# The first mixed rows of the convolutions, made inside the attention's last two tiles

## The chip, the cores and the metric

The kernel runs on one core of a Trainium2 chip. The metric is the time of one execution on the device in microseconds (us), and lower is better. Five engines take part, each with its own instruction queue: TensorE (PE in the profile, its weight loads PEld), VectorE (DVE), ScalarE (ACT), GpSimd (POOL) and SyncE (SP), which issues most DMAs.

## What is computed

The input is x of shape (8, 64, 64, 64), float32: 8 images, 64 channels. First comes one attention block whose sequence axis is the batch, then three residual steps of two 3x3 convolutions, then a ReLU. Cut to what matters:

```python
xn  = groupnorm8(x) * gn_g + gn_b
t   = tokens(conv1x1(xn, ciw) + cib) + pe
q, k, v = projections(layernorm(t))
z   = softmax(q @ k.T / sqrt(8)) @ v          # 8 heads, over the 8 images, at each pixel
t   = z @ wout.T + bout + t
m   = (layernorm(t) @ w1.T + b1) * gelu(t @ w2.T + b2) @ w3.T + b3
x   = conv1x1(image(m + t), cow) + cob + x
for _ in range(3):
    h = relu(conv3x3(x, w1) + b1)
    x = x + (conv3x3(h, w2) + b2) / 3
return relu(x)
```

## The kernel before

The program has three blocks, one after another, with a barrier of all engines between them: the preparation of the weights, the attention, and the convolutions (`setup_weights`, `attention_block`, `conv_steps`). All images stay in one SBUF buffer `xs`, whose 128 partitions are the 64 channels of even rows and the 64 channels of odd rows: 8 images of 32 row pairs ("slots") of 66 columns.

**Attention.** The pixels are cut into 32 tiles of two rows of all 8 images; tile t fills slot t of every image in `xs`. Each engine's `..._iteration` issues, in a fixed order written by hand, the stages of five tiles at once: stage 0 of tile t beside stage 4 of tile t-4. So in the last iterations only late stages are left. For the seam to the convolutions these are, in the order of the data: `pe_var2` (L619), `dve_var2` (L797), `pool_rstd2` (a power, L847), `act_rrep` (L726), `pe_rstd2` (L626), `dve_tn2` (L803), `pe_a` (L635), `dve_gated` (L815, two halves), `pe_out` (L649), `pe_cow` (L655), `dve_x` (L837, two halves, which write the tile's slot of `xs`). The products of the attention proper, `dve_p1` and `dve_p2` (L522, L532), multiply queries with keys and weights with values, 128x1024 elements each, four and four a tile; their buffers are `prod1` and a ring of four `qkv`, of which tile t uses number t mod 4. `pool_bias` (L738) adds the bias of queries and keys on GpSimd.

**Convolutions.** Two images at a time, 4 pairs of images times 3 steps, each with two convolutions (v = 0 from `xs`, v = 1 from `h`). Horizontally each pair of output columns is made from four products instead of six: `mixed[v][i]` holds for image i of the pair, for each slot, four rows of 32 columns. Two of them are differences of columns, one VectorE or GpSimd instruction for 8 slots (`outer`, L1136, 128x512 elements); the other two are a sum and a difference (`inner`, L1142 and L1143, 128x256 each). 8 slots are a chunk, and an image has four chunks, c = 0 to 3. TensorE multiplies 16 slots (a half q) at a time: `pe_products` (L1082) and, for the rows above and below, `pe_edges` (L1092). It waits on `inner_done[i][c]` and `outer_done[i][c]` for both chunks of the half and both images. A matmul of 128x512 in float32 shows as two in the trace. After that `act_m1`, `dve_sums`, `dve_y` gather the result, `act_hidden` makes `h`, `dve_x` adds to `xs`.

Before the first pair of images all 16 pieces of `mixed[0]` (two images, four chunks, inner and outer) are made at the start of the block: 12 by VectorE and four `inner` of image 1 by GpSimd, which first clears the border rows of the four `mixed` and of the two `h` and counts them in `zeroed`. TensorE waits for all six before its first product:

```python
        @block.tensor
        def _(pe):
            pe.wait_ge(zeroed, ZEROED)
            run(pe, pe_iteration)
```

Of the kernel before, what the change touches and what calls it, by code (L numbers as in the profile page):

```python
# [419 lines left out]
def attention_block(nc, d, top):  # L420


    with ExitStack() as ctx:  # L423
# [13 lines left out]
        qkv = [sb(f"qkv{k}", [P, B, 3 * C]) for k in range(RING)]  # L437
# [3 lines left out]
        prod1 = sb("prod1", [P, HD, S])  # L441
# [37 lines left out]
        edges_zeroed = sem("edges_zeroed")  # L479
# [329 lines left out]
        def dve_gated(dve, t, e):  # L809

            wait(dve, a_mm, 2 * t + e + 1)
            for d in range(2):
# [3 lines left out]
                                     of_half(gel, e), ALU.add, ALU.mult).then_inc(gated_done[e], 1)  # L816

# [20 lines left out]

        def pool_rstd1(pool, t):
# [172 lines left out]
def conv_steps(nc, d, top):  # L1012

    with ExitStack() as ctx:
# [16 lines left out]
        mixed = [[sb(f"mixed{v}_{i}", [P, SLOTS + 2, PRODS, DUO]) for i in range(2)] for v in range(2)]  # L1031
# [12 lines left out]
        inner_done, outer_done = of_image("inner_done", NC), of_image("outer_done", NC)  # L1044
        result_done = of_image("result_done", NW)
        ZEROED = 6
# [3 lines left out]
        def pairs(view):  # L1050

            return view.rearrange("p s (j two) -> p two s j", two=2)
# [24 lines left out]
        def pe_products(pe, g, v, q, j):  # L1077
            s0 = 1 + WIDE * q
# [54 lines left out]
        def outer(eng, v, i, c, x):  # L1133

            r = mixed[v][i][:, 1 + CHUNK * c:1 + CHUNK * (c + 1), 0:2, :].rearrange("p s two j -> p two s j")
            eng.tensor_tensor(r, pairs(x[:, :, 0:HW]), pairs(x[:, :, 2:2 + HW]), ALU.subtract).then_inc(outer_done[i][c], 1)  # L1136

        def inner(eng, v, i, c, x):

            r = mixed[v][i][:, 1 + CHUNK * c:1 + CHUNK * (c + 1), :, :]  # L1140
            even_odd = pairs(x[:, :, 1:1 + HW])
            eng.tensor_tensor(r[:, :, 2, :], even_odd[:, 0], even_odd[:, 1], ALU.add)  # L1142
            eng.tensor_tensor(r[:, :, 3, :], even_odd[:, 1], even_odd[:, 0], ALU.subtract).then_inc(inner_done[i][c], 1)  # L1143
# [197 lines left out]
        def _(pe):  # L1341
            pe.wait_ge(zeroed, ZEROED)
# [97 lines left out]
```

## Time and profile before

| what | us |
|---|---|
| median of 3 runs | 1152.56 |
| lowest and highest run | 1150.67, 1153.24 |
| the profiled execution's own time | 1151.02 |
| its span, from the first to the last instruction | 1149.2 |

In the profile, "L738" is line 738 of the kernel before. A row of the timeline gives the start, the length (of several instructions together where it ends in x2 or more), engine, line, operation, output<-input, shape, and in brackets the idle time before it with what ended it. Starts and lengths of neighbours can overlap a little, since the end of an instruction that is followed at once is drawn out by its pipeline. The row of a stretch gives for each engine the busy us and the number of instructions, then the granted TensorE clock (1.00 is full speed), the DMA share and GB/s.

### The profile page before, as it was taken

Reading aid. Unit: us, or ns where it says so; the run is one execution under the profiler, and the core shown is the slowest. Engines: PE = TensorE matmul, PEld = TensorE weight load, DVE = VectorE, ACT = ScalarE, POOL = GpSimd, SP = SyncE. Lnnn points to the kernel's source line nnn. Section 1 sums busy time; section 2 is a strip of 40 time slices with the busy share of each in tenths; the row PEclk is TensorE's granted clock in tenths of the full one; section 3 lists DMA queues with packets and bytes.
Section 4 is the critical chain, followed back from the end, with each engine's and each line's share of the span. In section 5 each row is a group of like instructions: output and inputs, shape, how many; then the busy total and the mean of one; then the engine's idle time right before and its main releaser. Section 6 shows DMA issues by size and latency. Waiting matters only on the chain. (4 is left out here: it accounts for less than half of the span.)

```text
span 1149.2 us, 20990 instructions
## 1 busy us (share of the span) xinstructions
PE 1076.2 (94%) x7238; PEld 603.5 (53%) x7238; DVE 1044.5 (91%) x1481; ACT 652.1 (57%) x1525; POOL 506.8 (44%) x416
## 2 busy tenths in 40 slices
PE   3269999999999999999978999999999999999996
PEld 3156777777877777778743333333333333333331
DVE  5459999999999999999967999999999999999996
ACT  4567889888888888888632233252233332342332
POOL 5134555445544554455314345344344444444340
PEclk9999999999999999999997999999999999999998
DMA  8110111111111111110000000030000200030003
GB/s 305 48 36 20 38 36 32 29 38 38 29 30 38 38 29 36 32 38 12 19 19 1 1 1 1 1 74 2 1 1 16 58 1 1 1 74 1 1 1 74
DMA packets 87544, 35.83 MB, mean 31 GB/s; under 512 B 70209, under 2 KB 86850, under 8 KB 86930
## 3 DMA queue, kind: packets, MB, share of 16 engines
q1 hardware_dynamic: 85634, 33.81, 11.0%
q8 instruction: 61, 1.00, 0.4%
q10 hardware_dynamic: 1040, 0.35, 0.2%
q0 software_dynamic: 768, 0.33, 0.1%
q14 instruction: 41, 0.34, 0.1%
HBM read 26.09 MB, written 8.39 MB: 30 GB/s over the span
## 5 line engine op out<-in xcount | busy, mean ns | idle before, releaser
L1082 PE MATMUL acc<-mixed,cwp 128*128 128x512 f32 x768 | 355.4, 608 | 4.4 <-DVE mixed L1143 2.9
L1100 ACT ACTIVATE y<-acc,cols 128x1024 f32<-128x1024 f32 x96 | 110.3, 1209 | 271.9 <-PE acc L1092 271.9
L1082 PEld LDWEIGHTS acc<-mixed,cwp 128*128 128x128 f32 x768 | 139.9, 191 | 218.6 <-issue 202.2
L1092 PE MATMUL acc<-mixed,cwp 64*64 64x512 f32 x1536 | 184.2, 600 | 0.0
L842 POOL TENSOR_TENSOR rstd<-var,half 128x8 f32<-128x8 f32 x32 | 80.7, 2522 | 216.8 <-DVE var L733 216.8
L522 DVE TENSOR_TENSOR prod<-qkv 128x1024 f32<-128x1024 f32 x128 | 155.6, 1219 | 7.6 <-POOL qkv L738 7.3
L532 DVE TENSOR_TENSOR prod<-attn,qkv 128x1024 f32<-128x1024 f32 x128 | 155.1, 1236 | 1.1
L1142 POOL TENSOR_TENSOR mixed<-xs 128x256 f32<-128x256 f32 x92 | 74.1, 806 | 159.9 <-DVE xs L1131 159.9
L1108 DVE TENSOR_TENSOR y<-y,acc 128x512 f32<-128x512 f32 x192 | 119.9, 681 | 18.0 <-ACT y L1100 17.8
L564 PE MATMUL cb<-consts,prod 128*128 128x128 f32 x1024 | 133.3, 279 | 0.0
L1116 DVE TENSOR_TENSOR y<-y,acc 128x512 f32<-128x512 f32 x192 | 124.4, 685 | 8.8 <-PE acc L1092 6.4
L583 PE MATMUL cb<-consts,prod 128*128 128x128 f32 x1024 | 128.2, 273 | 2.8 <-DVE prod L532 2.1
L564 PEld LDWEIGHTS cb<-consts,prod 128*128 128x128 f32 x1024 | 114.5, 145 | 18.8 <-issue 18.1
L583 PEld LDWEIGHTS cb<-consts,prod 128*128 128x128 f32 x1024 | 114.7, 141 | 4.5 <-DVE prod L532 3.4
L1092 PEld LDWEIGHTS acc<-mixed,cwp 64*64 64x64 f32 x1536 | 52.4, 132 | 122.3 <-issue 107.2
L738 POOL TENSOR_TENSOR qkv<-qkv,brep 128x1024 f32<-128x1024 f32 x32 | 106.3, 3321 | 9.0 <-ACT qkv L691 9.0
L847 POOL TENSOR_TENSOR rstd<-var,half 128x8 f32<-128x8 f32 x32 | 80.6, 2519 | 61.6 <-DVE var L797 61.6
L1123 ACT ACTIVATE h<-y 128x512 f32<-128x512 f32 x96 | 55.0, 625 | 90.4 <-DVE y L1116 89.5
L691 ACT ACTIVATE qkv<-qkv,rstd 128x192 f32<-128x192 f32 x256 | 92.1, 442 | 13.3 <-POOL rstd L842 13.1
L1142 POOL TENSOR_TENSOR mixed<-h 128x256 f32<-128x256 f32 x48 | 37.4, 779 | 133.4 <-ACT h L1123 133.4
L553 PE MATMUL q_ps<-basis,tt 64*128 64x256 f32 x512 | 76.4, 418 | 11.3 <-ACT tt L666 5.9
L1136 DVE TENSOR_TENSOR mixed<-xs 128x512 f32<-128x512 f32 x96 | 85.7, 934 | 0.8
(172 smaller groups left out, 1537.8 us busy)
## 6 DMA issues: line engine op xcount, KB each, us to landing
xs<-in_x SPq DMA_DIRECT2D x4, 2048.0 KB, 16.4
xa<-in_x SPq DMA_DIRECT2D x32, 256.0 KB, 2.7
xr<-in_x SPq DMA_DIRECT2D x64, 128.0 KB, 2.9
out_y<-xs SPq DMA_DIRECT2D x32, 256.0 KB, 4.6
cw<-in_L_conv_w POOLq DMA_DIRECT2D x2, 144.0 KB, 3.9
consts<-in_consts ACTq DMA_DIRECT2D x1, 192.0 KB
group<-in_consts SPq DMA_DIRECT2D x1, 64.0 KB
w1n<-in_L_conv_w ACTq DMA_DIRECT2D x1, 64.0 KB
```

What stands on the lines that cost most here:

```text
L522: return eng.tensor_tensor(out, q, kk, ALU.mult)
L532: return eng.tensor_tensor(out, a, v, ALU.mult)
L564: m = pe.matmul(b2[:, P * b:P * (b + 1)], prod1[:, e, P * b:P * (b + 1)], ident, start=(e == 0), stop=(e == HD - 1), is_transpose=True)
L583: m = pe.matmul(b4[:, TILE * p:TILE * (p + 1)], prod2[:, j, P * p:P * (p + 1)], ident, start=(j == 0 and p == 0), stop=(j == B - 1 and p = ...
L691: act.activation(qkv[k][:, i, :], qkv[k][:, i, :], ACT.Identity, scale=rstd1[:, i:i + 1]).then_inc(scaled_out, 1)
L738: pool.tensor_tensor(qk, qk, top["brep"][:, :].unsqueeze(1).broadcast_to([P, B, 2 * C]), ALU.add).then_inc(biased, 1)
L1082: pe.matmul(psum[PSUM_PAIR[v, q, j]][i][:, :, :], weights(v, i, j).rearrange("p n o -> p (n o)"), mixed[v][i][:, s0:s0 + WIDE, j, :], star ...
L1092: m = pe.matmul(psum[PSUM_PAIR[v, q, j]][i][out, :, :], edge_weights(v, i, j)[rows, :], mixed[v][i][rows, s0 + near:s0 + near + WIDE, j, : ...
L1100: act.activation(pairs(y[i][q][:, :, :]), m1, ACT.Identity, bias=cols[:, (6, 8)[v]:(7, 9)[v]]).then_inc(m1_out[i][q], 1)
L1108: m = dve.tensor_tensor(even_odd, even_odd, psum[PSUM_PAIR[v, q, 3]][i][:, :, :], op)
L1116: dve.tensor_tensor(even_odd, even_odd, psum[PSUM_PAIR[v, q, j]][i][:, :, :], ALU.add).then_inc(y_done[i][q][j], 1)
L1142: eng.tensor_tensor(r[:, :, 2, :], even_odd[:, 0], even_odd[:, 1], ALU.add)
```

## The change

Three quarters of the first pair's `mixed[0]` (chunks 0 to 2 of both images; 12 of the 16 pieces) are made in the attention block, in its last two iterations, beside tiles 30 and 31. The rows of these chunks come from tiles 0 to 23, which are long written then. For that `mixed[0]` becomes a view of two buffers `early` that live through the whole program. In the attention the first of them serves as `prod1` and the second as three of the four `qkv`; a piece of image 0 waits until the last tile's score transposes have read `prod1`, a piece of image 1 until tile 30's products have read `qkv`. The border rows are cleared there as well, the convolution block clears only four buffers instead of six, and TensorE now waits for `zeroed` only before the first product of v = 1.

```diff
-        qkv = [sb(f"qkv{k}", [P, B, 3 * C]) for k in range(RING)]
+        W3 = B * 3 * C
+        qkv = [top["early"][1][:, W3 * k:W3 * (k + 1)].rearrange("p (b c) -> p b c", b=B) for k in range(RING - 1)]
+        qkv += [sb(f"qkv{RING - 1}", [P, B, 3 * C])[:, :, :]]
...
-        prod1 = sb("prod1", [P, HD, S])
+        prod1 = top["early"][0][:, 0:HD * S].rearrange("p (e s) -> p e s", e=HD)
...
             dve.tensor_tensor(tn2[:, :], b2[:, :], cen2[:, :], ALU.mult).then_inc(tn2_done, 1)
+            if t == TILES - 1:
+                outer_ahead(dve, ((1, 1),))
...
                                      of_half(gel, e), ALU.add, ALU.mult).then_inc(gated_done[e], 1)
+            if t == TILES - 2 and e == 0:
+                outer_ahead(dve, ((0, 0), (0, 1), (1, 0)))
+            if t == TILES - 1 and e == 0:
+                outer_ahead(dve, ((0, 2), (1, 2)))
...
+        def free_for(eng, i):
+
+            if i == 0:
+                wait(eng, scoresT_mm, DUOS * TILES)
+            else:
+                wait(eng, p2_dve, DUOS * (TILES - 1))
+            wait(eng, edges_zeroed, 1)
+
+        def written(eng, c):
+
+            for d in range(2):
+                wait(eng, x_done[d], 8 * (c + 1))
+
+        def outer_ahead(dve, pieces):
+            for i, c in pieces:
+                free_for(dve, i)
+                written(dve, c)
+                mix_outer(dve, top["mixed_x"][i], top["outer_done"][i], c, x_piece(i, c))
...
         def pool_rstd2(pool, t):
+            if t == TILES - 2:
+                inner_ahead(pool, ((0, 0), (0, 1)))
             wait(pool, var2_done, t + 1)
             wait(pool, rrep_done, t)
             pool.tensor_tensor(rstd2[:, :], var2[:, :], top["half"][:, :], ALU.pow).then_inc(rstd2_done, 1)
+            if t == TILES - 2:
+                inner_ahead(pool, ((1, 0), (1, 1), (0, 2)))
+            if t == TILES - 1:
+                inner_ahead(pool, ((1, 2),))
...
-        ZEROED = 6
+        ZEROED = 4
+        LAST = NC - 1
...
         def pe_products(pe, g, v, q, j):
+            if g == 0 and v == 1:
+                pe.wait_ge(zeroed, ZEROED)
...
         def _(pe):
-            pe.wait_ge(zeroed, ZEROED)
             run(pe, pe_iteration)
...
-            for i, c, part in ((0, 0, inner), (0, 1, inner), (0, 0, outer), (1, 0, outer), (0, 1, outer), (1, 1, outer),
-                                (0, 2, inner), (0, 2, outer), (1, 2, outer), (0, 3, inner), (0, 3, outer), (1, 3, outer)):
+            for i, c, part in ((0, LAST, inner), (0, LAST, outer), (1, LAST, outer)):
                 mix_x(dve, -1, i, c, part)
...
-            for i, c, part in ((1, 0, inner), (1, 1, inner), (1, 2, inner), (1, 3, inner)):
+            for i, c, part in ((1, LAST, inner),):
                 mix_x(pool, -1, i, c, part)
```

`inner_ahead` does for GpSimd what `outer_ahead` does for VectorE, and clears the border rows ahead of chunk 0; `mix_outer` and `mix_inner` are the former `outer` and `inner` as functions of the program.

VectorE, from the variance of the last tile (var2 of tile 31) on; before:

```order
L797 TENSOR_SCALAR var2<-cb 128x8 [waits rstd2_done,var2_mm]
L837 SCALAR_TENSOR_TENSOR xs<-b7,cols,xr0 128x4x64 [waits cow_mm,xr_in0]
L837 SCALAR_TENSOR_TENSOR xs<-b5,cols,xr0 128x4x64 [waits cow_mm,xr_in0]
L803 TENSOR_TENSOR tn2<-cb,cen2 128x512 [waits a_mm,cen2_out,rstd2_mm]
L815 SCALAR_TENSOR_TENSOR gated<-b7,cols,gel 128x2x256 [waits gelu_out1,out_mm0,out_mm1,gelu_out0,a_mm]
L815 SCALAR_TENSOR_TENSOR gated<-b5,cols,gel 128x2x256 [waits gelu_out1,out_mm0,out_mm1,gelu_out0,a_mm]
L837 SCALAR_TENSOR_TENSOR xs<-b7,cols,xr1 128x4x64 [waits cow_mm,xr_in1]
```

and with the change, from the second half of tile 30's gate on (L1421 is an `outer` piece; early0 belongs to image 0, early1 to image 1):

```order
L819 SCALAR_TENSOR_TENSOR gated<-b5,cols,gel 128x2x256 [waits gelu_out1,out_mm0,out_mm1,gelu_out0,a_mm]
L1421 TENSOR_TENSOR early0<-xs 128x2x8x32 [waits x_done0,x_done1,edges_zeroed,scoresT_mm] x2
L1421 TENSOR_TENSOR early1<-xs 128x2x8x32 [waits x_done0,x_done1,edges_zeroed,p2_dve]
L799 TENSOR_SCALAR var2<-cb 128x8 [waits rstd2_done,var2_mm]
L845 SCALAR_TENSOR_TENSOR xs<-b7,cols,xr0 128x4x64 [waits cow_mm,xr_in0]
L845 SCALAR_TENSOR_TENSOR xs<-b5,cols,xr0 128x4x64 [waits cow_mm,xr_in0]
L805 TENSOR_TENSOR tn2<-cb,cen2 128x512 [waits a_mm,cen2_out,rstd2_mm]
L1421 TENSOR_TENSOR early1<-xs 128x2x8x32 [waits x_done0,x_done1,edges_zeroed,p2_dve]
L819 SCALAR_TENSOR_TENSOR gated<-b7,cols,gel 128x2x256 [waits gelu_out1,out_mm0,out_mm1,gelu_out0,a_mm]
L819 SCALAR_TENSOR_TENSOR gated<-b5,cols,gel 128x2x256 [waits gelu_out1,out_mm0,out_mm1,gelu_out0,a_mm]
L1421 TENSOR_TENSOR early0<-xs 128x2x8x32 [waits x_done0,x_done1,edges_zeroed,scoresT_mm]
L1421 TENSOR_TENSOR early1<-xs 128x2x8x32 [waits x_done0,x_done1,edges_zeroed,p2_dve]
```

Three pieces now stand ahead of var2 of tile 31, one between tn2 and the gate of tile 31, and two between this gate and the last write of `xs`.

GpSimd, from the power of tile 29 (the first rstd2) on; before:

```order
L847 TENSOR_TENSOR rstd2<-var2,half 128x8 [waits rrep_done,var2_done] x3
L423 UNCONDITIONAL_BRANCH
L1357 UNCONDITIONAL_BRANCH [waits barrier_Pool_Activation_PE_DVE_SP_gather]
L1362 MEMSET mixed0_0 128x2x128
L1362 MEMSET mixed1_0 128x2x128
L1363 MEMSET h0 128x32x2
L1362 MEMSET mixed0_1 128x2x128
```

and with the change (L1428 and L1429 are the two instructions of an `inner` piece, L874 clears the border rows):

```order
L887 TENSOR_TENSOR rstd2<-var2,half 128x8 [waits rrep_done,var2_done]
L874 MEMSET early0 128x2x128 [waits x_done0,x_done1,edges_zeroed,scoresT_mm]
L1428 TENSOR_TENSOR early0<-xs 128x8x32
L1429 TENSOR_TENSOR early0<-xs 128x8x32
L1428 TENSOR_TENSOR early0<-xs 128x8x32 [waits x_done0,x_done1,edges_zeroed,scoresT_mm]
L1429 TENSOR_TENSOR early0<-xs 128x8x32
L887 TENSOR_TENSOR rstd2<-var2,half 128x8 [waits rrep_done,var2_done]
L874 MEMSET early1 128x2x128 [waits x_done0,x_done1,edges_zeroed,p2_dve]
L1428 TENSOR_TENSOR early1<-xs 128x8x32
L1429 TENSOR_TENSOR early1<-xs 128x8x32
L1428 TENSOR_TENSOR early1<-xs 128x8x32 [waits x_done0,x_done1,edges_zeroed,p2_dve]
L1429 TENSOR_TENSOR early1<-xs 128x8x32
```

Two pieces stand between the powers of tiles 29 and 30; three pieces follow that of tile 30, ahead of the one of tile 31, of which the rows show the first two; one more follows that of tile 31.

TensorE, first instructions of the convolution block; before:

```order
L1340 UNCONDITIONAL_BRANCH [waits barrier_Pool_Activation_PE_DVE_SP_release]
L1082 MATMUL acc0_0<-mixed0_0,cwp0 128x512 [waits inner_done0_1,inner_done0_0,zeroed]
L1082 MATMUL acc0_1<-mixed0_1,cwp0 128x512 [waits inner_done1_1,inner_done1_0]
L1082 MATMUL acc1_0<-mixed0_0,cwp0 128x512 [waits inner_done0_1,inner_done0_0]
L1082 MATMUL acc1_1<-mixed0_1,cwp0 128x512 [waits inner_done1_1,inner_done1_0]
```

and with the change:

```order
L1379 UNCONDITIONAL_BRANCH [waits barrier_Pool_Activation_PE_DVE_SP_release]
L1127 MATMUL acc0_0<-early0,cwp0 128x512 [waits inner_done0_1,inner_done0_0]
L1127 MATMUL acc0_1<-early1,cwp0 128x512 [waits inner_done1_1,inner_done1_0]
L1127 MATMUL acc1_0<-early0,cwp0 128x512 [waits inner_done0_1,inner_done0_0]
L1127 MATMUL acc1_1<-early1,cwp0 128x512 [waits inner_done1_1,inner_done1_0]
```

The wait for `zeroed` is gone from the first product, and the four pieces that the first two products wait for are made before the barrier.

## Rows read from the trace of the kernel before

**Rows 1.** The page: span, busy time by engine, granted clock in 40 slices
```profile
span 1149.2 us, 20990 instructions
...
PE 1076.2 (94%) x7238; PEld 603.5 (53%) x7238; DVE 1044.5 (91%) x1481; ACT 652.1 (57%) x1525; POOL 506.8 (44%) x416
...
PEclk9999999999999999999997999999999999999998
```

**Rows 2.** Chain of work in order of time, 606 to 664: start, us, what
```profile
606.05 0.56 POOL mixed L1362 x2
...
611.21 8.41 PE acc L1082 x14
619.62 3.59 PE acc L1092 x32
...
656.27 7.06 PE acc L1082 x16
```

**Rows 3.** Timeline of PE and DVE at the attention's start, 43 to 46: start, us, instruction
```profile
43.87 0.35 DVE L314 TENSOR_TENSOR tcol<-pset,pet 128x2 f32<-128x2 f32 x2
...
44.76 1.13 PE L541 MATMUL q_ps<-xa,resT 64*64 64x128 f32 x16 [1.39 <-PEq L44]
```

**Rows 4.** Timeline of PE, 606 to 624
```profile
607.67 2.04 PE L1082 MATMUL acc<-mixed,cwp 128*128 128x512 f32 x2 [2.92 <-DVE mixed L1143]
611.21 8.41 PE L1082 MATMUL acc<-mixed,cwp 128*128 128x512 f32 x14 [1.50 <-POOL mixed L1143]
```

**Rows 5.** Stretches of the seam: us, busy of PE, PEld, DVE, ACT, POOL, granted clock
```profile
540.00:556.30 16.30, 16.30 (x143) 12.31 (x141) 15.87 (x22) 14.21 (x41) 8.56 (x4) 1.00 0.08 18
...
599.00:606.00 7.00, 4.22 (x20) 1.07 (x16) 2.29 (x4) 0.00 (x0) 0.00 (x0) 0.50 0.00 0
...
615.00:616.00 1.00, 1.00 (x2) 0.28 (x2) 1.00 (x4) 0.00 (x0) 0.00 (x0) 0.71 0.00 0
```

**Rows 6.** Timeline of DVE, 584 to 624
```profile
585.79 1.21 DVE L532 TENSOR_TENSOR prod<-attn,qkv 128x1024 f32<-128x1024 f32 x1
...
590.63 1.41 DVE L815 SCALAR_TENSOR_TENSOR gated<-b,cols,gel 128x512 f32<-128x512 f32 x2 [0.31 <-PE b L635]
594.25 0.17 DVE L797 TENSOR_SCALAR var<-cb 128x8 f32<-128x8 f32 x1 [2.20 <-PE cb L619]
...
597.54 0.69 DVE L803 TENSOR_TENSOR tn<-cb,cen 128x512 f32<-128x512 f32 x1 [1.72 <-PE cb L626]
600.25 1.41 DVE L815 SCALAR_TENSOR_TENSOR gated<-b,cols,gel 128x512 f32<-128x512 f32 x2 [2.02 <-PE b L635]
604.89 0.88 DVE L837 SCALAR_TENSOR_TENSOR xs<-b,cols,xr 128x256 f32<-128x256 f32 x2 [3.23 <-PE b L655]
606.09 0.42 DVE L1142 TENSOR_TENSOR mixed<-xs 128x256 f32<-128x256 f32 x1 [0.33 <-PEq L423]
...
607.44 4.17 DVE L1136 TENSOR_TENSOR mixed<-xs 128x512 f32<-128x512 f32 x4
...
622.01 2.48 DVE L1108 TENSOR_TENSOR y<-y,acc 128x512 f32<-128x512 f32 x4 [4.95 <-ACT y L1100]
```

**Rows 7.** Timeline of POOL, 570 to 607
```profile
570.79 2.56 POOL L847 TENSOR_TENSOR rstd<-var,half 128x8 f32<-128x8 f32 x1 [9.86 <-DVE var L797]
583.28 2.55 POOL L847 TENSOR_TENSOR rstd<-var,half 128x8 f32<-128x8 f32 x1 [9.94 <-DVE var L797]
594.49 1.64 POOL L847 TENSOR_TENSOR rstd<-var,half 128x8 f32<-128x8 f32 x1 [8.66 <-DVE var L797]
```

**Rows 8.** Views of single lines: duration ns min/median/max, first and last start
```profile
L738 POOL TENSOR_TENSOR qkv<-qkv,brep x32: 2341/3432/3438, 59.1 to 557.5; 128x1024 f32<-128x1024 f32 x32
...
L522 DVE TENSOR_TENSOR prod<-qkv x128: 1215/1216/1227, 61.5 to 567.0; 128x1024 f32<-128x1024 f32 x128
...
L1136 DVE TENSOR_TENSOR mixed<-xs x96: 681/1096/1117, 607.4 to 1101.5; 128x512 f32<-128x512 f32 x96
...
L1142 POOL TENSOR_TENSOR mixed<-xs x92: 607/622/1131, 607.3 to 1103.1; 128x256 f32<-128x256 f32 x92
```

More of the change, by code:

```diff
@@ L837, in dve_x, with x_piece, inner_ahead @@
             dve.scalar_tensor_tensor(x_view(t, d), x_psum(d), cols[:, 4:5], xr_view(k, d), ALU.add, ALU.add).then_inc(x_done[d], 1)
+        def x_piece(i, c):
+            return xs[:, i, 8 * c:8 * (c + 1), :]
+        def free_for(eng, i):
[12 more added lines that the diff above has]
+                mix_outer(dve, top["mixed_x"][i], top["outer_done"][i], c, x_piece(i, c))
+        def inner_ahead(pool, pieces):
+            for i, c in pieces:
+                free_for(pool, i)
+                written(pool, c)
+                if c == 0:
+                    pool.memset(top["mixed_x"][i][:, 0:SLOTS + 2:SLOTS + 1, :, :], 0.0).then_inc(pads_zeroed, 1)
+                mix_inner(pool, top["mixed_x"][i], top["inner_done"][i], c, x_piece(i, c))
         def pool_rstd1(pool, t):
@@ L1030, in conv_steps @@
         xs, cols = top["xs"], top["cols"]
-        mixed = [[sb(f"mixed{v}_{i}", [P, SLOTS + 2, PRODS, DUO]) for i in range(2)] for v in range(2)]
+        mixed = [top["mixed_x"], [sb(f"mixed_h{i}", [P, SLOTS + 2, PRODS, DUO]) for i in range(2)]]
         h = [sb(f"h{i}", [P, SLOTS, PADW]) for i in range(2)]
@@ L1133, in outer @@
         def outer(eng, v, i, c, x):
-            r = mixed[v][i][:, 1 + CHUNK * c:1 + CHUNK * (c + 1), 0:2, :].rearrange("p s two j -> p two s j")
-            eng.tensor_tensor(r, pairs(x[:, :, 0:HW]), pairs(x[:, :, 2:2 + HW]), ALU.subtract).then_inc(outer_done[i][c], 1)
+            mix_outer(eng, mixed[v][i], outer_done[i], c, x)
         def inner(eng, v, i, c, x):
[L1140 to L1143, printed above, removed]
+            mix_inner(eng, mixed[v][i], inner_done[i], c, x)
         def mix_h(eng, g, i, c, part):
@@ L1360, in _ @@
             for i in range(2):
-                for v in range(2):
-                    pool.memset(mixed[v][i][:, 0:SLOTS + 2:SLOTS + 1, :, :], 0.0).then_inc(zeroed, 1)
+                pool.memset(mixed[1][i][:, 0:SLOTS + 2:SLOTS + 1, :, :], 0.0).then_inc(zeroed, 1)
                 pool.memset(h[i][:, :, 0:PADW:PADW - 1], 0.0).then_inc(zeroed, 1)
-            for i, c, part in ((1, 0, inner), (1, 1, inner), (1, 2, inner), (1, 3, inner)):
+            for i, c, part in ((1, LAST, inner),):
                 mix_x(pool, -1, i, c, part)
@@ L1374, in _, with column_pairs, mix_outer, mix_inner @@
             sp.wait_ge(stored, STORED)
+def column_pairs(view):
+    return view.rearrange("p s (j two) -> p two s j", two=2)
+def mix_outer(eng, mixed, done, c, x):
+    r = mixed[:, 1 + 8 * c:1 + 8 * (c + 1), 0:2, :].rearrange("p s two j -> p two s j")
+    eng.tensor_tensor(r, column_pairs(x[:, :, 0:HW]), column_pairs(x[:, :, 2:2 + HW]), ALU.subtract).then_inc(done[c], 1)
+def mix_inner(eng, mixed, done, c, x):
+    r = mixed[:, 1 + 8 * c:1 + 8 * (c + 1), :, :]
+    even_odd = column_pairs(x[:, :, 1:1 + HW])
+    eng.tensor_tensor(r[:, :, 2, :], even_odd[:, 0], even_odd[:, 1], ALU.add)
+    eng.tensor_tensor(r[:, :, 3, :], even_odd[:, 1], even_odd[:, 0], ALU.subtract).then_inc(done[c], 1)
 def program(nc, d):
@@ L1386, in program @@
             "xs": sb("xs", [P, B, SLOTS, PADW]),
+            "early": [sb("early0", [P, (SLOTS + 2) * PRODS * DUO]), sb("early1", [P, 9 * 8 * C])],
         }
+        top["mixed_x"] = [buf[:, 0:(SLOTS + 2) * PRODS * DUO].rearrange("p (s j w) -> p s j w", s=SLOTS + 2, j=PRODS)
+                          for buf in top["early"]]
+        for name in ("inner_done", "outer_done"):
+            top[name] = [[ctx.enter_context(nc.semaphore(f"{name}{i}_{c}")) for c in range(4)] for i in range(2)]
         with ExitStack() as inner:
```

7 lines of the change are left out of this document (3 added, 4 removed).

## The prediction

> **What bounds the kernel now.** The page says that the core is busy nearly everywhere: TensorE 1076.2 of 1149.2 us, and its granted clock is full in every slice but the last and one near 600 us [rows 1]. So the question is where TensorE stands still, and I read the chain of waits from there. From 611.21 us to the end of the stretch shown the chain is TensorE alone, product after product, and just before it is GpSimd from 606.05 to 611.21 [rows 2]: the seam between the attention and the convolutions. Every microsecond that TensorE starts earlier there is passed on to the end, because the chain behind it is its own queue.
>
> The seam in the timelines: VectorE's last write of `xs` begins at 604.89 and ends at 605.77, then come 0.33 us of barrier, then mixing from 606.09 [rows 6]. TensorE gets one product done (two instructions) at 607.67, waits 1.50 us for GpSimd's second `inner` piece, and runs without a gap from 611.21 [rows 4]. All of this happens at the lower level of the clock: 0.50 from 599 to 606, and a mean of 0.71 between 615 and 616, which puts the rise to full speed at 615.58 (0.42 of that microsecond at 1.00, the rest at 0.50) [rows 5]. So the lower level (1.2 instead of 2.4 GHz) lasted 4.37 us into the gapless run.
>
> **The change, part by part.**
>
> *Removed from the seam.* TensorE no longer waits for `zeroed`, and all that the eight products of half q = 0 need lies ready at the barrier. When does it start? VectorE started 0.33 us after the last write [rows 6]. At the barrier ahead of the attention TensorE started at 44.76, 0.54 us after VectorE's last instruction there ended (43.87 + 0.35) [rows 3]. I take 0.54: 605.77 + 0.54 = 606.3. Bounds: 606.1, as VectorE, and 607.67, where TensorE starts now (if something other than `zeroed` holds it).
>
> *The products.* Sixteen instructions at the full clock take 7.06 us in the chain, 0.44 each; at half the clock that is 0.88 [rows 2]. Test on the seam as it is: 4.37 us / 0.88 = 5 at half clock, and 9 x 0.44 = 4.0, together 8.4 us, as the row says (8.41). With the change all 16 are in one run: 5 at half clock in 4.37 us and 11 x 0.44 = 4.85, so 9.2 us from 606.3, and the edges follow at 615.5 instead of 619.62 [rows 2]. **That is 4.1 us.** The unknown in it is the clock's rise. No row shows an earlier start, so I bound it: if the rise stayed at 615.58, 9.28 us would hold 10.5 instructions, the other 5.5 take 2.4, the edges start at 618.0 and 1.7 us are gained; if the clock were full at once, 16 x 0.44 ends at 613.4 and 6.3 us are gained. I take the value in between because it repeats what the row shows: the gapless run began 1.5 us after a busy stretch and still had 4.37 us at the lower level; with the change the gap behind the attention's last matmuls, which the last write waits for until 604.89 [rows 6], is about as long.
>
> *What remains at the start of the convolutions.* VectorE has two short instructions and two `outer`, GpSimd four clearings and one `inner`. At the dearest, four at the crowded 1.04 us (4.17 / 4 [rows 6]) after 1 us of clearing, all is done by 611.3. The second half needs it behind the edges, after 619, so it costs nothing. VectorE's next work waits for ScalarE (4.95 us at 622.01 [rows 6]) and moves with TensorE.
>
> *Added to the attention on GpSimd.* Two pieces and a clearing follow the power that ends at 573.35; the next power is due at 583.28. Three pieces and a clearing follow that power's end at 585.83; the next is due at 594.49 [rows 7]. An instruction of an `inner` piece takes 0.61 us alone and up to 1.13 beside VectorE [rows 8]: two pieces 2.4 to 4.5 us in a gap of 9.9, three 3.7 to 6.8 and a clearing of 0.3 in one of 8.7. The last piece follows the last power, when GpSimd has nothing else to do. No power is late: cost 0.
>
> *Added on VectorE.* One `outer` takes 0.68 us alone, 1.04 to 1.12 beside GpSimd's mixing [rows 6, 8]. Three stand behind the gate that ends at 592.04; var2 of the last tile starts at 594.25, where the timeline names TensorE's sums as what VectorE waited for. Three times 0.68 ends at 594.1: it fits with 0.15 us to spare, provided GpSimd is done by 592, and at 0.61 an instruction it is done near 590.6, even after waiting for the product of 585.79 to 587.0 [rows 6]. One `outer` stands behind tn2 (ends 598.23), with 2.02 us idle before the gate; two stand behind this gate (ends 601.66), with 3.23 us idle before the last write [rows 6]. They fit at either price. Cost 0, and 0.9 us if the three are crowded (592.04 + 3 x 1.04 = 595.16).
>
> *Do the added pieces slow the others?* The rows show a mutual effect: the bias addition on GpSimd takes 2.34 us at its shortest and 3.43 at the median, while VectorE's products beside it keep 1.215 to 1.227; but VectorE's `outer` goes from 0.68 to 1.10 in company [rows 8]. The Trainium skill ("SBUF — State Buffer", section "SBUF: two separate sides") describes it as an exclusive lock: GpSimd against a VectorE operation with two SBUF inputs, the first to start holds the shared port for its whole instruction and the other blocks. The trace agrees as far as it goes: 2.34 plus about one product of 1.1 is 3.43. In the stretches where GpSimd will mix, VectorE's gate, tn2 and write of `xs` read the PSUM buffers b and cb [rows 6]; the exception is a product, which at 585.79 is under way before GpSimd is free at 585.83 [rows 6, 7]. By these rows the cost is 0; with the order of the two turned round, the product would come 0.6 us late, which is priced below.
>
> *Moved buffers.* `prod1` and three of the ring lie elsewhere now. The products take the same time on all four buffers of the ring (128 of them within 0.012 us [rows 8]), so cost 0.
>
> **Sum.** 0 - 4.1 = -4.1 us. The profiled execution (1151.02 of its own, span 1149.2) would come to 1146.9. The median shown is 1.5 us above that one; on it I forecast 1152.56 - 4.1 = **1148.5 us**.
>
> **Rivals.**
> - *The clock rises sooner* after the start, since the run is no longer interrupted: up to 6.3 us, 1146.3. For it: the earlier activity of the seam comes closer to it. Against: 4.37 us after a similar gap. Chance 0.10.
> - *The clock rises no sooner than now*, so that the earlier start is spent at half speed: 1.7 us, 1150.9. For it: nothing in the trace shows what the rise hangs on. Chance 0.12.
> - *The tail of the attention is held up* because VectorE's three pieces meet GpSimd's and var2 of the last tile comes 0.9 us late; the whole chain to the last write is one of single waits, so all of it counts: -3.2, 1149.4. It is 0.6 us late (one instruction of 0.61 [rows 8]) if instead the product of 585.79 finds a piece of GpSimd in front of it: -3.5, 1149.0. Against: the order of starts in the timelines, by 0.04 us there and 0.15 us at var2. The Trainium skill ("SBUF — State Buffer", same section) would have either wait be a whole instruction of the other engine. Chance 0.07.
> - *TensorE starts late* at 607.67 for a reason that `zeroed` hides now: -2.7, 1149.9. Chance 0.05.
> - *Slower:* the moved buffers slow the attention's products. VectorE is busy 15.87 of 16.30 us a tile, 0.43 idle [rows 5]. Eight products a tile: from 0.054 us each on, it becomes the bound; at 0.08 each a tile takes 0.21 us longer, 32 tiles 6.7, and 1152.56 - 4.1 + 6.7 = 1155.2. It turns to slower from 0.07 on. Against it speaks the even time on four addresses; chance 0.03.
>
> **Numbers.** The forecast has 0.63. A measurement of this kernel tells from no change only what is over 0.2%, 2.3 us. The forecast, the sooner clock, the held tail and the late start lie beyond that (0.85), the unmoved clock within (0.12), the moved buffers on the other side (0.03). The range runs from 1145.8, the sooner clock with half a microsecond for the spread of runs (1150.67 to 1153.24), to 1150.4, the late start with the same; outside lie the unmoved clock and the slower case.
>
> **What would show it.** Right: TensorE's first product within 0.3 us of 606.3 (relative to the last write of `xs`: 0.54 us after it), sixteen instructions without a gap, five of them at half clock, edges some 4 us earlier; var2 of the last tile again right behind TensorE's sums, the last write of `xs` unmoved; the eight products of a tile at 1.22 us. Wrong: a wait on VectorE ahead of var2's own start, powers that follow a piece on GpSimd at once, a lower clock that lasts beyond 612, or tiles of more than 16.3 us.

## The result and the profile after

The changed kernel takes 1148.12 us (median of 8 runs, 1145.5 to 1149.25), against 1152.3 for the kernel before (8 runs beside them, 1150.55 to 1153.24). The ratio is 0.9965, with a 95% interval of 0.9953 to 0.9976: 4.2 us less. The forecast was 4.1 less. The profiled execution took 1145.88 of its own, with a span of 1144.1.

The chain of waits of the changed kernel at the seam, in order of time (start, us, what):

```profile
605.23 0.19 issue
605.43 8.83 PE acc L1127 x16
614.26 3.59 PE acc L1137 x32
617.85 2.34 PE acc L1127 x5
```

Before, five microseconds of GpSimd stood here, then fourteen products, and the edges at 619.62 [rows 2]. Now TensorE's own queue is the chain from the barrier on, and the edges (L1137) stand at 614.26.

TensorE's timeline there, from the last tile's first projection on:

```profile
597.95 1.42 PE L637 MATMUL b<-tn,w1T 64*128 64x512 f32 x4 [0.78 <-DVE tn L805]
600.90 1.97 PE L651 MATMUL b<-gated,w3T 128*64 128x256 f32 x8 [1.53 <-DVE gated L819]
602.80 1.13 PE L657 MATMUL b<-z,cowT 64*64 64x256 f32 x8
605.43 8.83 PE L1127 MATMUL acc<-early,cwp 128*128 128x512 f32 x16 [1.49 <-PEq L423]
```

One run of sixteen, behind one wait of 1.49 us, has taken the place of two and fourteen, behind waits of 2.92 and 1.50 us [rows 4]. VectorE's timeline, with three L1421 pieces behind the gate of tile 30 and the last write of `xs` at 604.07:

```profile
590.28 1.41 DVE L819 SCALAR_TENSOR_TENSOR gated<-b,cols,gel 128x512 f32<-128x512 f32 x2 [0.31 <-PE b L637]
591.61 1.89 DVE L1421 TENSOR_TENSOR early<-xs 128x512 f32<-128x512 f32 x3
593.90 0.17 DVE L799 TENSOR_SCALAR var<-cb 128x8 f32<-128x8 f32 x1 [0.39 <-PE cb L621]
...
600.76 1.28 DVE L1421 TENSOR_TENSOR early<-xs 128x512 f32<-128x512 f32 x2
604.07 0.88 DVE L845 SCALAR_TENSOR_TENSOR xs<-b,cols,xr 128x256 f32<-128x256 f32 x2 [2.03 <-PE b L657]
605.27 0.43 DVE L1428 TENSOR_TENSOR early<-xs 128x256 f32<-128x256 f32 x1 [0.33 <-PEq L423]
```

Each added piece lies in time in which VectorE waited before: what is left of the wait ahead of var2 is 0.39 us (2.20 before), of that ahead of the last write 2.03 (3.23 before [rows 6]), and both are still ended by TensorE. GpSimd's timeline, with two pieces between the first powers and three behind the second, of which the rows show some instructions:

```profile
572.96 0.31 POOL L874 MEMSET early<- 128x256 f32 x1
573.23 1.42 POOL L1428 TENSOR_TENSOR early<-xs 128x256 f32<-128x256 f32 x1
574.61 0.61 POOL L1429 TENSOR_TENSOR early<-xs 128x256 f32<-128x256 f32 x1
...
582.93 2.56 POOL L887 TENSOR_TENSOR rstd<-var,half 128x8 f32<-128x8 f32 x1 [6.57 <-DVE var L799]
...
589.38 0.61 POOL L1429 TENSOR_TENSOR early<-xs 128x256 f32<-128x256 f32 x1
594.14 1.66 POOL L887 TENSOR_TENSOR rstd<-var,half 128x8 f32<-128x8 f32 x1 [4.15 <-DVE var L799]
```

The powers are still released by VectorE's variance, with 6.57 and 4.15 us to spare, so no piece held one up. And the view of stretches, a tile of the attention and three at the seam (us, busy of PE, PEld, DVE, ACT, POOL, granted clock):

```profile
540.00:556.30 16.30, 16.30 (x142) 12.30 (x141) 15.87 (x22) 14.22 (x41) 8.57 (x4) 1.00 0.08 18
598.00:599.00 1.00, 1.00 (x4) 0.25 (x4) 0.50 (x1) 0.00 (x0) 0.00 (x0) 0.84 0.00 0
599.00:606.00 7.00, 3.98 (x19) 1.57 (x18) 4.21 (x9) 0.00 (x0) 0.76 (x5) 0.50 0.00 0
608.00:609.00 1.00, 1.00 (x3) 0.39 (x2) 0.00 (x0) 0.00 (x0) 0.14 (x1) 0.54 0.00 0
```

A tile of the attention takes what it took: VectorE is busy for 15.87 us in a stretch of 16.30 [rows 5], and from one bias addition of GpSimd to the next are 16.29 us in both kernels (524.94 to 541.23 before, 524.59 to 540.88 now). The clock is at 1.2 GHz from 598.7 (a mean of 0.84 in that microsecond) to 608.9 (a mean of 0.54), then full: 3.5 us of the run of sixteen at the lower level.

**Where the time went.** From 619.62 to 614.26 are 5.36 us, in three parts. The gate of tile 30 already stands 0.35 earlier (590.28 against 590.63), which is a matter of the two executions, not of the change: the bias addition of 492.38 us in the kernel before is already 0.34 earlier, long ahead of the first moved piece. From the end of that gate to the end of the last write of `xs` it is 13.26 us (591.69 to 604.95) against 13.73 (592.04 to 605.77): 0.47, of which the first projection of the last tile shows most, 1.42 us (597.95 above) where it took 1.90 before, as the clock fell later. The row of before:

```profile
598.28 1.90 PE L635 MATMUL b<-tn,w1T 64*128 64x512 f32 x4 [0.78 <-DVE tn L803]
```

And from the last write to the edges it is 9.31 (604.95 to 614.26) against 13.85: **4.54 us**. This third part is where the change acts, though the clock has a share in it too. The span is shorter by 5.1. The medians differ by 4.2; the profile is one execution of each, and the next section shows how the clock moves that.

### The profile page after: what moved, and what is told of

It is laid out like the page before. It is cut to its first block and busy times, and to the rows that moved or that the text cites. A ratio compares the mean times of both kernels' runs of the same rounds, so it can differ in the third digit from the quotient of the medians.

```text
span 1144.1 us, 21014 instructions
## 1 busy us (share of the span) xinstructions
PE 1074.3 (94%) x7238; PEld 603.3 (53%) x7238; DVE 1039.7 (91%) x1475; ACT 651.9 (57%) x1525; POOL 510.6 (45%) x422
## 5 line engine op out<-in xcount | busy, mean ns | idle before, releaser
L1127 PE MATMUL acc<-mixed_h,cwp 128*128 128x512 f32 x384 | 177.6, 605 | 0.0
L1127 PE MATMUL acc<-early,cwp 128*128 128x512 f32 x384 | 176.1, 607 | 1.5 <-PEq L423 1.5
L1428 POOL TENSOR_TENSOR early<-xs 128x256 f32<-128x256 f32 x95 | 77.0, 810 | 160.2 <-DVE xs L1176 160.2
L566 PE MATMUL cb<-consts,early 128*128 128x128 f32 x1024 | 133.6, 280 | 0.0
L585 PE MATMUL cb<-consts,prod 128*128 128x128 f32 x1024 | 128.2, 273 | 2.8 <-DVE prod L534 2.1
L566 PEld LDWEIGHTS cb<-consts,early 128*128 128x128 f32 x1024 | 114.6, 144 | 18.8 <-issue 18.1
L524 DVE TENSOR_TENSOR early<-early 128x1024 f32<-128x1024 f32 x96 | 116.6, 1219 | 7.4 <-POOL early L740 7.1
L534 DVE TENSOR_TENSOR prod<-attn,early 128x1024 f32<-128x1024 f32 x96 | 116.8, 1241 | 0.8
L585 PEld LDWEIGHTS cb<-consts,prod 128*128 128x128 f32 x1024 | 114.6, 141 | 4.5 <-DVE prod L534 3.4
L1428 POOL TENSOR_TENSOR mixed_h<-h 128x256 f32<-128x256 f32 x48 | 37.4, 780 | 134.3 <-ACT h L1168 134.3
L1137 PE MATMUL acc<-mixed_h,cwp 64*64 64x512 f32 x768 | 93.5, 602 | 0.0
L1137 PE MATMUL acc<-early,cwp 64*64 64x512 f32 x768 | 90.7, 598 | 0.0
L1421 DVE TENSOR_TENSOR early<-xs 128x512 f32<-128x512 f32 x96 | 83.7, 912 | 0.8
```

The lines of the kernel that those rows point to most:

```text
L524: return eng.tensor_tensor(out, q, kk, ALU.mult)
L534: return eng.tensor_tensor(out, a, v, ALU.mult)
L566: m = pe.matmul(b2[:, P * b:P * (b + 1)], prod1[:, e, P * b:P * (b + 1)], ident, start=(e == 0), stop=(e == HD - 1), is_transpose=True)
L585: m = pe.matmul(b4[:, TILE * p:TILE * (p + 1)], prod2[:, j, P * p:P * (p + 1)], ident, start=(j == 0 and p == 0), stop=(j == B - 1 and p = ...
L1127: pe.matmul(psum[PSUM_PAIR[v, q, j]][i][:, :, :], weights(v, i, j).rearrange("p n o -> p (n o)"), mixed[v][i][:, s0:s0 + WIDE, j, :], star ...
L1137: m = pe.matmul(psum[PSUM_PAIR[v, q, j]][i][out, :, :], edge_weights(v, i, j)[rows, :], mixed[v][i][rows, s0 + near:s0 + near + WIDE, j, : ...
```

## Experiments

Each kernel is compared with the runs of the kernel before that were taken beside it. The change once more, only the moved buffers, only GpSimd's pieces and the change with TensorE kept busy ran together (before: 1151.47, 17 runs); then the four kernels with ten matmuls that follow it (1152.34, 11 runs); then only VectorE's pieces and the wait for the cleared borders (1152.27, 15 runs).

**The change once more.** The same kernel, run anew beside the next ones.

> The changed kernel once more, as the measure for its neighbours. Theory (TensorE starts 5 us earlier at the seam, nothing is paid in the attention's tail): 4.0 us below the kernel before, about 1148.3, with runs between 1145.5 and 1149.3 as shown. Second theory (the gain is partly a matter of when the clock rises, so it differs from execution to execution): runs of one kernel differ by up to 3.7 us, and the longer ones have the lower mean granted clock.

Measured: 1146.97 us (1145.22 to 1149.43, 6 runs), ratio 0.9966 (0.9953 to 0.9978). The gain repeats. The longer executions have the lower mean clock, as the second theory said (the last section lists them). The profiled execution, one of the longer ones (1149.09), shows what the shorter one above does not. TensorE's run at the seam:

```profile
607.97 9.56 PE L1127 MATMUL acc<-early,cwp 128*128 128x512 f32 x16 [1.49 <-PEq L423]
```

Two stretches of the same execution, one far ahead of the seam and one within the run:

```profile
60.00:80.00 20.00, 13.53 (x84) 9.68 (x84) 10.17 (x11) 9.78 (x41) 6.00 (x3) 0.84 0.05 15
...
612.00:613.00 1.00, 1.00 (x2) 0.34 (x1) 0.00 (x0) 0.00 (x0) 0.00 (x0) 0.55 0.00 0
```

The start is the same 0.47 us after the last write (607.50), but the clock becomes full only at 612.9, 4.9 us into the run, which then takes 9.56 instead of 8.83. And the clock was also low in a stretch near 75 us, ahead of any moved piece (mean 0.84 from 60 to 80, with 0.50 from 74 on; the execution above and that of before have 1.00; the kernel before with ten matmuls, further down, has it too, so it is not the change's). The gate of tile 30 stands at 592.16 there, 1.9 us later. At the seam this execution gives less than the first: from the end of the gate to the end of the last write it takes 13.93 us (593.57 to 607.50; 13.73 before), and from there to the edges at 617.52 another 10.02, 3.8 us less than before instead of 4.5. So one kernel's executions differ by the clock in two places.

**Only the moved buffers.** All pieces and all clearings are back at the start of the convolutions; `prod1`, three of the ring and `mixed[0]` stay in the two `early` buffers.

```diff
-                outer_ahead(dve, ((0, 0), (0, 1), (1, 0)))
...
-                inner_ahead(pool, ((0, 0), (0, 1)))
...
-            for i, c, part in ((1, LAST, inner),):
+            for i, c, part in ((1, 0, inner), (1, 1, inner), (1, 2, inner), (1, 3, inner)):
...
+            pe.wait_ge(zeroed, ZEROED)
             run(pe, pe_iteration)
```

> The change's buffers alone: prod1, three of the qkv ring and mixed[0] share the two early buffers, but all 16 pieces are made at the start of the convolutions and TensorE waits for all clearings there, as before. Theory (buffers cost nothing, the gain is the earlier start): same time as the kernel before, 1152.3, within 1 us; TensorE's gapless run begins 5 us after the barrier; a tile takes 16.28 us. Rival (moved buffers slow the products): over 1154, products above 1.22 us.

Measured: 1152.44 us (11 runs), ratio 1.0007 (0.9999 to 1.0016). The line view of the products of queries and keys, by input buffer (duration in ns, min/median/max; `early` is moved, `qkv` is the one that stayed):

```profile
L524 DVE TENSOR_TENSOR early<-early x96: 1212/1216/1228, 61.4 to 552.2; 128x1024 f32<-128x1024 f32 x96
L524 DVE TENSOR_TENSOR early<-qkv x32: 1212/1215/1225, 106.2 to 568.1; 128x1024 f32<-128x1024 f32 x32
```

TensorE at the seam of this kernel:

```profile
609.38 2.04 PE L1113 MATMUL acc<-early,cwp 128*128 128x512 f32 x2 [2.91 <-DVE early L1418]
612.93 8.74 PE L1113 MATMUL acc<-early,cwp 128*128 128x512 f32 x14 [1.50 <-POOL early L1418]
```

The products take the same on the moved buffers as on the one that stayed, and the waits at the seam are those of before. The slower rival, products above 1.22 us and a time above 1154, is refuted. The interval still allows a cost of up to 1.8 us; bias additions are 16.29 us apart here too (526.03 to 542.32), so nothing in the trace shows one.

**Only GpSimd's pieces early.** The six `inner` pieces stay where the change put them; the six `outer` pieces of VectorE go back to the start of the convolutions.

```diff
-                outer_ahead(dve, ((0, 0), (0, 1), (1, 0)))
...
-            for i, c, part in ((0, LAST, inner), (0, LAST, outer), (1, LAST, outer)):
+            for i, c, part in ((0, 0, outer), (1, 0, outer), (0, 1, outer), (1, 1, outer), (0, 2, outer), (1, 2, outer),
+                                (0, LAST, inner), (0, LAST, outer), (1, LAST, outer)):
```

> GpSimd's six inner pieces are made in the attention as in the change; VectorE's six outer pieces are made at the start of the convolutions, first those of chunks 0 and 1. TensorE's first eight instructions need only inner pieces and take 3.5 to 5.3 us; the four outer pieces of the first half take VectorE 2.5 to 4.2 us from the barrier. Theory (what TensorE waited for at the seam was GpSimd's four inner pieces): the whole gain, same time as the change, 1148.1, no gap in TensorE's first run. Rival (the outer pieces are needed early too): a gap of 1 to 3 us behind the eighth instruction, 1149 to 1151.

Measured: 1146.52 us (1144.52 to 1147.6, 5 runs), ratio 0.9958 (0.9945 to 0.9971), where the change has 0.9966 beside the same runs. VectorE's timeline behind the barrier:

```profile
606.10 4.55 DVE L1416 TENSOR_TENSOR early<-xs 128x512 f32<-128x512 f32 x6 [0.33 <-PEq L423]
```

TensorE's, beside it:

```profile
606.25 7.10 PE L1121 MATMUL acc<-early,cwp 128*128 128x512 f32 x16 [1.49 <-PEq L423]
```

And the microsecond ahead of the run:

```profile
605.00:606.00 1.00, 0.00 (x0) 0.00 (x0) 0.77 (x2) 0.00 (x0) 0.00 (x0) 0.97 0.00 0
```

The first four products, eight instructions, use the `inner` columns alone and last until 606.25 + 8 x 0.44 = 609.8. The fifth needs four of the `outer` pieces, done at 606.10 + 4 x 0.76 = 609.1. So TensorE starts as soon as with the change (0.48 us after the last write) and does not wait within the run. In this execution the clock was full from about 605.1 on, before the run began, so sixteen took 7.10: what the rival of the sooner clock had supposed, though in another kernel than the change.

**Only VectorE's pieces early.** The opposite part: six `outer` pieces in the attention, all `inner` pieces and all six clearings at the start of the convolutions. TensorE's first product does not wait for `zeroed` here.

```diff
-                inner_ahead(pool, ((0, 0), (0, 1)))
...
-            for i, c, part in ((0, LAST, inner), (0, LAST, outer), (1, LAST, outer)):
+            for i, c, part in ((0, 0, inner), (0, 1, inner), (0, 2, inner),
+                                (0, LAST, inner), (0, LAST, outer), (1, LAST, outer)):
...
-            for i, c, part in ((1, LAST, inner),):
+            for i, c, part in ((1, 0, inner), (1, 1, inner), (1, 2, inner), (1, 3, inner)):
```

> The counterpart of inner_only: VectorE's six outer pieces are made in the attention as in the change, GpSimd makes none there and all inner pieces stay at the start of the convolutions, four of them on GpSimd behind its six clearings. Theory (TensorE waited for GpSimd's two pieces of the first half): TensorE's gapless run begins 4.5 to 5.4 us behind the last write of xs, as before (5.44), so 0 to 1 us gained, 0.999 to 1.000 of the kernel before. Rival (the outer pieces carry half of the gain): 2 us, 0.998 or less.

Measured: 1151.92 us (11 runs), ratio 0.9995 (0.9986 to 1.0003). GpSimd's timeline at the seam:

```profile
608.19 0.19 POOL L1395 MEMSET h<- 128x64 f32 x1
608.29 0.74 POOL L1424 TENSOR_TENSOR early<-xs 128x256 f32<-128x256 f32 x1
...
610.51 0.79 POOL L1425 TENSOR_TENSOR early<-xs 128x256 f32<-128x256 f32 x1
```

And TensorE's:

```profile
608.71 2.05 PE L1121 MATMUL acc<-early,cwp 128*128 128x512 f32 x2 [2.92 <-DVE early L1425]
611.45 7.70 PE L1121 MATMUL acc<-early,cwp 128*128 128x512 f32 x14 [0.70 <-POOL early L1425]
```

GpSimd clears and then makes two pieces until 611.30, and TensorE waits for the second; the gapless run begins 4.64 us after the last write (606.81). Before it was 5.44. So the whole gain comes with the six `inner` pieces, and the six `outer` add nothing that these runs can separate. Of the six `inner`, which GpSimd makes in the change, VectorE had made the three of image 0 before, and one of these held the first product: it starts 1.90 us after the last write in both kernels (608.71 here, 607.67 before), each time released by VectorE's second piece, here without any wait for `zeroed`. So to take that wait away alone would have brought nothing. Whether the three pieces of image 1 alone would do was not tried.

**The change with TensorE kept busy.** To take the clock out of the comparison, ten matmuls that nobody reads are put where TensorE waited in the last iterations: 4, 1, 3 and 2 of them, behind `pe_cow` of tile 30 and behind `pe_rstd2`, `pe_a` and `pe_cow` of tile 31. They are extra work.

```diff
+        KEEP = (4, 1, 3, 2)
...
+        def pe_keep(pe, n):
+            for g in range(2):
+                wait(pe, raw_out[g], TILES)
+                wait(pe, squares_out[g], TILES)
+            for _ in range(n):
+                pe.matmul(q_ps[:, 0, 0, :], ident, top["consts"][:, 0:4 * C], start=True, stop=True)
...
+            if t == TILES + 3:
+                pe_keep(pe, KEEP[1])
...
```

> The change, with ten matmuls of 128x256 added on TensorE that nothing reads, in its gaps of the attention's last two iterations and ahead of the barrier: 4 behind pe_cow of tile 30, 1 behind pe_rstd2, 3 behind pe_a, 2 behind pe_cow of tile 31. At full clock they take 0.44 us each and fit the gaps of 2.06, 0.78, 1.5 and 1.5 us. Theory (the lower clock at the seam costs the change about 4 instructions of 0.44 us in the first run and 1.7 us in the last tile's chain): granted clock stays 1.00 over the seam, 3.4 us below the change, about 1144.7, and runs of it differ by less than 1.5 us. Rival (the clock falls for another reason than TensorE's idle time): granted clock 0.50 as before, the added matmuls take 0.88 each and overrun the gaps, 1148 to 1151.

Measured: 1143.28 us (1142.26 to 1144.12, 5 runs), ratio 0.993 (0.9918 to 0.9942), 3.7 us below the change beside it. TensorE's timeline with two of the four groups (L912, two rows for one matmul):

```profile
598.95 1.56 PE L912 MATMUL q_ps<-consts 128*128 128x256 f32 x6
600.56 1.08 PE L652 MATMUL b<-gated,w3T 128*64 128x256 f32 x8
601.58 0.66 PE L658 MATMUL b<-z,cowT 64*64 64x256 f32 x8
602.17 1.13 PE L912 MATMUL q_ps<-consts 128*128 128x256 f32 x4
603.75 0.67 PE L1144 MATMUL acc<-early,cwp 128*128 128x512 f32 x1 [0.45 <-PEq L423]
```

A stretch of it:

```profile
600.00:604.00 4.00, 3.50 (x24) 1.76 (x23) 2.98 (x7) 0.00 (x0) 0.44 (x3) 1.00 0.00 0
```

The clock stays full across the seam. From the end of the gate of tile 30 to the end of the last write it is 11.61 us (591.64 to 603.25) instead of 13.26, and the run of sixteen takes 7.11 instead of 8.83. The spread of the runs was to shrink below 1.5 us and is 1.9: the stretch near 75 us is still low in some executions. The rival, that the clock falls for another reason than TensorE's waits, is refuted at the seam.

**The kernel before with the same ten matmuls**, and with them the change cut to chunks 0 and 1:

> The kernel before with the same ten added matmuls, without any piece made early. Theory (two separate terms, the earlier start and the clock): the last tile's chain is 1.7 us shorter; TensorE still waits for GpSimd's second piece until 5.4 us behind the last write of xs, its 14 instructions take 6.2 us instead of 8.3 if the clock holds over that wait: 3.9 us below the kernel before (0.9966), and warm lies 4.1 us below this one. If the clock falls in the wait: only 1.7 us (0.9985). Rival (the early pieces gain only by way of the clock): the time of warm, 0.993.

> As warm, but only the pieces of chunks 0 and 1 are made early, eight of sixteen; chunk 2 is made at the start of the convolutions ahead of chunk 3. Theory (TensorE needs chunk 2 only for the edges of the first half, 7 us after its start, and the second half another 3.7 us later; VectorE and GpSimd need about 7.5 and 5.2 us for all that is left): the time of warm, 0.993, no gap on TensorE. Rival (the second half waits): a gap of up to 1 us ahead of the second half's products, 0.994.

Measured: 1148.88 us (7 runs, 0.9973, 0.9962 to 0.9983) for the kernel before with the ten, and 1143.47 (5 runs, 0.9924, 0.9912 to 0.9937) for two chunks instead of three. TensorE in the first of them:

```profile
606.61 1.10 PE L1099 MATMUL acc<-mixed,cwp 128*128 128x512 f32 x2 [1.88 <-DVE mixed L1160]
610.16 8.63 PE L1099 MATMUL acc<-mixed,cwp 128*128 128x512 f32 x14 [2.45 <-POOL mixed L1160]
```

And the two microseconds of that wait:

```profile
607.00:608.00 1.00, 0.71 (x2) 0.00 (x0) 1.00 (x2) 0.00 (x0) 1.00 (x2) 1.00 0.00 0
608.00:609.00 1.00, 0.00 (x0) 0.00 (x0) 1.00 (x2) 0.00 (x0) 1.00 (x2) 0.57 0.00 0
```

From the end of the gate of tile 30 to the end of the last write (593.09 to 604.69) the kernel before now takes 11.60 us instead of 13.73, and its first product runs at the full clock (1.10 for two instructions, 2.04 before). But then TensorE waits 2.45 us for GpSimd, the clock falls to 1.2 GHz in that wait, and the fourteen take 8.63. The Trainium skill ("TensorE: Matmul & The Clock Gate", section "HAM oscillation — how this bites in real kernels") describes this form in a kernel that waits for DMAs: the wait between two bursts of matmuls is long enough that the clock drops, and the next burst starts at the low level. The trace agrees in form: the wait of 2.45 us, behind one of 1.88, is for GpSimd, the clock falls 0.4 us into it, and the next matmuls run low until 615.0. By the trace the gate-to-edges time of the kernel before is shorter by 1.95 us with the ten (592.04 to 619.62, now 593.09 to 618.72); the medians differ by 3.5. This profile is the longest of its seven runs (1150.02) and has the low stretch near 75 us. The two values expected were 0.9966 for a clock that holds over the wait and 0.9985 for one that falls. The trace shows it fall, but the interval holds 0.9966 and leaves 0.9985 just outside: whether it falls in every execution is not shown. The rival, that the early pieces gain only by way of the clock (0.993), is refuted. With the clock kept up ahead of the seam the change, of two chunks, is worth 1148.88 - 1143.47 = 5.4 us by the medians; that it is worth more than without (4.2) does not follow, as the intervals are as wide as the difference. Two chunks do as well as three: TensorE's run in that kernel has no gap (7.11 us), and the third chunk's pieces are made beside it.

**GpSimd's pieces alone, and VectorE's crowded, both with the ten.** The first is the kernel with only GpSimd's six pieces early. The second puts all six `outer` pieces ahead of var2 of the last tile, where they are too long for the wait: the rival of the held tail.

```diff
-                outer_ahead(dve, ((1, 1),))
...
-                outer_ahead(dve, ((0, 0), (0, 1), (1, 0)))
...
-                outer_ahead(dve, ((0, 2), (1, 2)))
+                outer_ahead(dve, ((0, 0), (0, 1), (1, 0), (1, 1), (0, 2), (1, 2)))
```

> The kernel of inner_only (only GpSimd's six pieces early) with the ten added matmuls of warm. Theory (the outer pieces cost and give nothing in the attention): the time of warm, 0.993 of the kernel before, and TensorE's sixteen instructions at the full clock without a gap in 7.0 us; the closest case is the ninth instruction, 3.5 us after the start, which needs the four outer pieces of the first half, done 2.5 to 3.6 us after the barrier. Rival (at the full clock TensorE overtakes VectorE there): a gap of up to 1 us, 0.994.

> As warm, but all six outer pieces stand on VectorE ahead of var2 of the last tile instead of three there and three later. Theory (the tail is a chain of single waits, and the change fits because its three pieces end 0.4 us before TensorE's sums): the six end 1.4 us after them, so var2, the power and everything behind come 1.4 us later, 1.4 us above warm (0.9942 against 0.993). Rival (the tail has slack that takes them up): the time of warm. If the longer gap lowers the clock, up to 3.4 us more.

Measured: 1142.46 us (1142.08 to 1143.52, 5 runs), 0.9918 (0.9904 to 0.9931), for GpSimd's pieces alone with the ten. It is the lowest ratio of this study, though its interval overlaps those of the two kernels with ten matmuls and `outer` pieces in the attention as well (0.993 with three chunks, 0.9924 with two). TensorE's sixteen take 7.10 us without a gap there. 1144.98 (5 runs), 0.9935 (0.9922 to 0.9947), for the crowded one, whose VectorE shows:

```profile
593.68 3.69 DVE L1434 TENSOR_TENSOR early<-xs 128x512 f32<-128x512 f32 x6
597.29 0.16 DVE L800 TENSOR_SCALAR var<-cb 128x8 f32<-128x8 f32 x1
```

var2 now follows the six pieces without a wait, and from the end of the gate to the end of the last write it is 12.94 us (593.77 to 606.71) instead of 11.61: 1.3 us late, against 1.4 expected, with the clock still full. That is the price of pieces that do not fit the wait, by the trace; in the run times the intervals overlap. Three pieces there, as in the change, leave 0.39 us of the wait.

**The wait for the cleared borders.** The change with the ten matmuls, and TensorE's wait for `zeroed` back ahead of its first product.

```diff
         def _(pe):
+            pe.wait_ge(zeroed, ZEROED)
             run(pe, pe_iteration)
```

> As warm, but TensorE waits at the start of the convolutions for GpSimd's four remaining clearings (zeroed), as the kernel before did for six. In warm these clearings end 0.7 us behind the barrier and TensorE starts 0.2 us behind it. Theory (the moved wait is a small part of the gain): TensorE starts 1.0 us behind the barrier, 0.8 us above warm (0.9937). Rival (the wait overlaps with TensorE's own start): the time of warm, 0.993.

Measured: 1144.41 us (1142.85 to 1145.24, 5 runs), 0.9927 (0.9914 to 0.9941). TensorE at the seam:

```profile
606.17 7.13 PE L1142 MATMUL acc<-early,cwp 128*128 128x512 f32 x16 [1.09 <-POOL h L1415]
```

It starts 1.14 us after the last write (605.03) instead of 0.50: 0.64 us by the trace, expected 0.8. In the times of the runs it can't be told apart from the same kernel without the wait (0.993).

## Why the prediction was right, and where it missed

- **The seam as the place.** Right. 4.54 of the 5.36 us lie between the last write and the edges in one execution, 3.8 us are gained there in the other; the sum had 4.1.
- **The start 0.54 us after the last write.** Measured 0.48 here, 0.47 in the other execution and 0.50 with the ten matmuls. The barrier ahead of the attention was a good row for it. The rival of the late start is refuted. But the wait for `zeroed`, which the forecast took away here, was not what held the first product at 607.67: that was VectorE's second `inner` piece.
- **Sixteen products in 9.2 us.** This term has no one value: 8.83 in the profiled execution, 9.56 in the other, 7.10 in one of the kernel with only GpSimd's pieces, where the clock was full at the start. The forecast took the row of before (4.37 us of the run at the lower clock); measured were 3.5 and 4.9, so four or five and a half instructions at half clock instead of five. That 9.2 lies between the two is partly luck: the forecast gave no reason for the moment of the rise, and the runs did not settle what sets it. It differs between executions of one kernel, so it was not one question with a rival on either side. The sooner clock in full was seen in another kernel only, and the clock no sooner (9.3 us at the lower level) in none. The median is over such executions; a profile shows one of them.
- **No cost in the tail.** Right: var2, both powers and the last write still wait for the same things as before. The spare time ahead of var2 was 0.39 us, forecast 0.15, because the three pieces in a row took 0.63 each instead of 0.68. The step that was missed is small: the last write was to be unmoved, and came 0.47 us earlier against the gate in one execution and 0.20 later in the other, by the clock. The crowded kernel shows that the rival was real: 1.3 us by the trace when the pieces don't fit.
- **GpSimd behind the product.** The order of starts held: GpSimd's first piece behind a power lies behind VectorE's product and takes 1.42 us instead of 0.61, twice (573.23 and 585.72), and no product is late. The forecast had named only the second of these.
- **Moved buffers at nothing.** Right for the products, 1.212 to 1.228 us on either buffer; in the time of the runs a cost of up to 1.8 us stays open.
- **What the forecast did not say** is that half of the change brings nothing that the runs can separate. It listed all eight products' inputs as ready at the barrier. But the gapless run waited only for `inner` pieces, last for GpSimd's second behind its clearings; with the `inner` pieces alone early the gain is all there, with only VectorE's `outer` pieces early it is 0.8 us by the trace (4.64 against 5.44) and none in the runs.

## What to carry to other kernels

At a barrier between two blocks, look in the timeline for the pieces that the next block's first products wait for, and move these into idle time before the barrier; what is made beside running products, and in time for the later ones, needs no moving. Ahead of a moved piece, compare its length with the wait of the instruction behind it: 1.89 us fitted a wait of 2.20, six pieces of 3.69 did not and cost 1.3. And when a bottleneck TensorE has waits in the latency chain ahead of a seam, unread matmuls in those waits keep its clock up: 3.7 us here, nearly as much as the change itself.

## What the runs showed of the hardware beyond that

- Executions of one kernel differ by stretches at 1.2 GHz, near 75 us and at the seam. The six runs of the change once more, with the mean granted clock of each: 1145.22 at 0.993, 1145.69 at 0.990, 1145.79 at 0.993, 1148.15 at 0.989, 1149.09 at 0.986, 1149.43 at 0.986. The kernels with ten extra matmuls still show the first stretch in some executions. What sets it off is not settled. In the two traces of the change TensorE's wait ahead of the matmuls at 73.1 us is 1.05 us where the clock stays full and 2.42 where it falls at 73.6, because the 24 matmuls that begin at 65.7 took 4.70 and 3.32 us (the view gives 1.00 for both, so ahead of its first change it is no measure of the clock). But with GpSimd's pieces alone and the ten matmuls the clock falls at 77.4 behind a wait of only 0.82 there, so that wait does not decide it alone.
- The clock that the ten matmuls had kept up fell in the kernel before while TensorE waited for GpSimd at the seam (1.00 from 607 to 608, 0.57 in the next microsecond). So this wait cost its own 2.45 us and then the slower products behind it, 8.63 us for fourteen, where sixteen take 7.11 at the full clock.
- A GpSimd addition of 128x256 that meets a VectorE product of 128x1024 under way takes 1.42 us instead of 0.61. The Trainium skill ("SBUF — State Buffer", section "SBUF: two separate sides") has the later one blocked until the earlier instruction is over. The trace agrees but for 0.13 us: the product began at 572.96 and took 1.21, so it ended 0.94 us after the addition's start at 573.23, and the addition is 0.81 longer than alone.
- VectorE's `outer` of 128x512 takes 0.63 us beside an idle GpSimd (1.89 for three) and 0.86 beside GpSimd's mixing at the seam.
